# Graph layer and expert FFN on one core: sums into the aggregate two units behind, one-hot slots by step, a float16 step signal

## The edit

VectorE adds a unit's bank into the aggregate two units behind instead of one, from the other bank register, and TensorE's unit u waits for `s_acc` of u + 1 instead of u. The one-hots get three sets of slots, chosen by the step's place in the ring, and lie in an unused part of `raw`; the first unit of a step waits for matmuls of the unit two back, a further unit in the same step for those of the unit just ahead. The step signal becomes a 1x1 float16 matmul instead of a 128x1 float32 one. ScalarE applies relu to step 0 before it copies step 1, and VectorE does the units of step 0 before the adds of step 1. TensorE runs 24 float16 matmuls of 128x512 into an unused bank before the edges. `keep_warm` is only moved up.

```diff
--- before.py
+++ after.py
@@ -38,6 +38,7 @@
     TAILP = E - NFULL * STEP
     NSTEP = NFULL + 1
     RING = 5
+    HOT_SLOT = (0, 1, 0, 1, 2)
     HALVES = 2
     HJ = J // HALVES
     ROUNDS = NSTEP // RING
@@ -107,6 +108,7 @@
         oT = at("oT", O_AGG, [KD, NP])
         raw = at("raw", O_RAW, [SRING, PIECE])
         u32 = raw[:, 2, 0:2 * BANK].rearrange("p (r n) -> p r n", r=2)
+        hots = at("hots", O_RAW + 16 * KB, [3, J, P])
 
         ea = at("ea", O_G, [RING, J, D])
         xg = at("xg", O_G + 40 * KB, [RING, J, D])
@@ -138,7 +140,6 @@
         before = sb("before", [P, P], F16)
         ones = sb("ones", [P, P], F16)
         node = sb("node", [P, NP], F16)
-        onehot = sb("onehot", [P, J, P])
         tok_i = sb("tok_i", [P, NT], I32)
         tok = sb("tok", [P, NT])
         valid = sb("valid", [P, NT])
@@ -290,7 +291,6 @@
                 sp.dma_start(raw[:, i, :].rearrange("p (k d) -> p k d", k=KD), w.rearrange("(k p) d -> p k d", p=P)
                              ).then_inc(s_w12[i], 16)
 
-
             def load_gu(e, q):
                 for half, w in enumerate((w_gate, w_up)):
                     sp.dma_start(raw[:, q % SRING, :].rearrange("p (k t c) -> p k t c", k=KD, t=2)[:, :, half, :],
@@ -467,15 +467,17 @@
 
             act.wait_ge(s_turned, 1)
             to_psum(0, 0, 1)
+            relu(0, 1)
+            to_psum(1, 1, 1)
             with act.Fori(0, ROUNDS - 1) as i:
                 for r in range(RING):
-                    to_psum((r + 1) % RING, i * RING + (r + 1), i + 1 + (r + 1) // RING)
-                    relu(r, i * RING + (r + 1))
-            for r in range(RING):
+                    to_psum((r + 2) % RING, i * RING + (r + 2), i + 1 + (r + 2) // RING)
+                    relu((r + 1) % RING, i * RING + (r + 2))
+            for r in range(RING - 1):
                 g = NSTEP - RING + r
-                if g + 1 < NSTEP:
-                    to_psum((r + 1) % RING, g + 1, ROUNDS, J if g + 1 < NFULL else 1)
-                relu(r, g + 1, J if g < NFULL else 1)
+                if g + 2 < NSTEP:
+                    to_psum((r + 2) % RING, g + 2, ROUNDS, J if g + 2 < NFULL else 1)
+                relu(r + 1, g + 2, J if g + 1 < NFULL else 1)
 
             for i, w in enumerate((W1_h, W2_h)):
                 act.wait_ge(s_w12[i], 16)
@@ -639,11 +641,11 @@
             dve.memset(ids_i[:, 1, :], NOWHERE).then_inc(s_padids, 1)
             dve.memset(x_sb[:, NT - 1, :], 0.0).then_inc(s_padx, 1)
             fresh(dve.memset(first[:, :], 0.0))
-            fresh(dve.memset(ps[:, 0, :], 0.0))
+            fresh(dve.memset(ps[:, 0:2, :], 0.0))
             settled()
 
             dve.sem_inc(s_acc, 1)
-            dve.sem_inc(s_seg, J)
+            dve.sem_inc(s_seg, 2 * J)
 
             def moments(c):
                 fresh(dve.bn_stats(stats[:, c, :], x_sb[:, c, :]))
@@ -719,40 +721,48 @@
 
             unit = dve.alloc_register("unit")
             behind = dve.alloc_register("behind")
+            older = dve.alloc_register("older")
+            matmuls = dve.alloc_register("matmuls")
             dve.reg_mov(unit, 1)
             dve.reg_mov(behind, 0)
+            dve.reg_mov(older, 0)
 
             def accumulate(u):
 
-                k = dve.snap(behind, min_val=0, max_val=NT - 1)
+                k = dve.snap(older, min_val=0, max_val=NT - 1)
                 dve.wait_ge(s_seg, u * J)
                 dve.wait_ge(s_acc, u)
                 a = agg[:, bass.ds(k, 1), :].rearrange("p a d -> p (a d)")
-                b = ps[:, bass.ds((u + 1) % 2, 1), :].rearrange("p a d -> p (a d)")
+                b = ps[:, bass.ds(u % 2, 1), :].rearrange("p a d -> p (a d)")
                 dve.tensor_tensor(a, a, b, ALU.add).then_inc(s_acc, 1)
-
-            def segment(g, width=J):
+                dve.reg_mov(older, dve.snap(behind, min_val=0, max_val=NT - 1))
+
+            def segment(g, r, width=J):
 
                 lo, hi = (dve.value_load(span_v[0:1, k, bass.ds(g, 1)], min_val=0, max_val=NT - 1) for k in (0, 1))
+                dve.reg_mov(matmuls, dve.snap(unit, min_val=1, max_val=NSTEP * NT) * J)
                 with dve.Fori(lo, hi + 1) as k:
                     u = dve.snap(unit, min_val=1, max_val=NSTEP * NT)
+                    done = dve.snap(matmuls, min_val=J, max_val=(NSTEP * NT + 1) * J)
                     for j in range(width):
-                        dve.wait_ge(s_seg, u * J - (J - 1) + j)
-                        dve.tensor_tensor(onehot[:, j, :], node[:, bass.ds(k * P, P)],
+                        dve.wait_ge(s_seg, done - (J - 1) + j)
+                        dve.tensor_tensor(hots[:, HOT_SLOT[r], j, :], node[:, bass.ds(k * P, P)],
                                           dstT[:, bass.ds(g, 1), j].broadcast_to([P, P]), ALU.is_equal
                                           ).then_inc(s_hot, J // width)
                     accumulate(u)
                     dve.reg_mov(behind, k)
                     dve.reg_add(unit, unit, 1)
+                    dve.reg_mov(matmuls, u * J + 2 * J)
 
             dve.wait_ge(s_agg0, len(GROUPS))
             add(0, 0, 1)
+            dve.wait_ge(s_spanv, 1)
+            segment(0, 0)
             add(1, 1, 1)
-            dve.wait_ge(s_spanv, 1)
             with dve.Fori(0, ROUNDS - 1) as i:
                 for r in range(RING):
-                    segment(i * RING + r)
                     add((r + 2) % RING, i * RING + (r + 2), i + 1 + (r + 2) // RING)
+                    segment(i * RING + (r + 1), (r + 1) % RING)
             def split_low(i):
 
                 w, h = ((W1_l, W1_h), (W2_l, W2_h))[i]
@@ -762,14 +772,16 @@
 
             for r in range(RING):
                 g = NSTEP - RING + r
-                if g == NFULL:
-                    split_low(0)
-                segment(g, J if g < NFULL else 1)
                 if r + 2 < RING:
                     add(r + 2, g + 2, ROUNDS, J if g + 2 < NFULL else 1)
-            accumulate(dve.snap(unit, min_val=1, max_val=NSTEP * NT + 1))
-            products = dve.snap(unit, min_val=1, max_val=NSTEP * NT + 1)
-            dve.wait_ge(s_acc, products + 1)
+                if r + 1 < RING:
+                    if g + 1 == NFULL:
+                        split_low(0)
+                    segment(g + 1, r + 1, J if g + 1 < NFULL else 1)
+            units = dve.snap(unit, min_val=1, max_val=NSTEP * NT + 1)
+            accumulate(units)
+            accumulate(units + 1)
+            dve.wait_ge(s_acc, units + 2)
             dve.sem_inc(s_agg, 1)
 
             def aggregate_low(a, b):
@@ -1088,6 +1100,11 @@
                     ins = pe.matmul(o, ll, rh, start=False, stop=last, skip_group_check=True)
                 return ins
 
+            def keep_warm(n, bank=6):
+
+                for _ in range(n):
+                    pe.matmul(ps[:, bank, :], ones[:, :], node[:, 0:BANK], start=True, stop=True)
+
             pe.wait_ge(s_const, 2)
             pe.wait_ge(s_idf, 1)
             for t, bank in ((0, 4), (1, 5)):
@@ -1114,7 +1131,7 @@
                         last = turn(2 + c % 2, k * P, xn[:, c, k * P:(k + 1) * P])
                     last.then_inc(s_xnt, 1)
             pe.wait_ge(s_xntc, NT)
-
+            keep_warm(24, 2)
 
             unit = pe.alloc_register("unit")
             pe.reg_mov(unit, 1)
@@ -1124,16 +1141,16 @@
                 with pe.Fori(lo, hi + 1) as k:
                     u = pe.snap(unit, min_val=1, max_val=NSTEP * NT)
                     pe.wait_ge(s_msg, count)
-                    pe.wait_ge(s_acc, u)
+                    pe.wait_ge(s_acc, u + 1)
                     acc = ps[:, bass.ds(u % 2, 1), :].rearrange("p a d -> p (a d)")
                     parts = P if width == J else TAILP
                     for j in range(width):
                         pe.wait_ge(s_hot, u * J - (J - 1) + j)
-                        pe.matmul(acc, onehot[0:parts, j, :], ea[0:parts, r, j, :], start=(j == 0),
+                        pe.matmul(acc, hots[0:parts, HOT_SLOT[r], j, :], ea[0:parts, r, j, :], start=(j == 0),
                                   stop=(j == width - 1)).then_inc(s_seg, J // width)
                     pe.reg_add(unit, unit, 1)
 
-                pe.matmul(ps[:, 2, 0:1], ident[:, :], ident[:, 0:1], start=True, stop=True).then_inc(s_step, 1)
+                pe.matmul(ps[0:1, 2, 0:1], ones[:, 0:1], ones[:, 0:1], start=True, stop=True).then_inc(s_step, 1)
 
             pe.wait_ge(s_spanv, 1)
             with pe.Fori(0, ROUNDS - 1) as i:
@@ -1190,11 +1207,6 @@
                     pe.wait_ge(s_w12l, 2)
                 second_layer(n - 1)
             second_layer(NC - 1)
-
-            def keep_warm(n, bank=6):
-
-                for _ in range(n):
-                    pe.matmul(ps[:, bank, :], ones[:, :], node[:, 0:BANK], start=True, stop=True)
 
             keep_warm(18)
```

## The program it belongs to

```python
xn = _layernorm(x)
msg = jax.nn.relu(xn[src] + edge_attr)                      # 20000 x 512
agg = jax.ops.segment_sum(msg, dst, num_segments=1250)
h = xn + agg
h = jax.nn.relu(h @ W1 + b1) @ W2 + b2
h = xn + h
h = (h - h.mean(0)) * jax.lax.rsqrt(h.var(0) + 1e-5) * gamma + beta
x = x + h
x = x + moe(_layernorm(x), router_w, w_gate, w_up, w_down)  # 8 experts, top 2, hidden 1024
```

## Baseline

| what | value |
|---|---|
| time, median of 3 runs | 796.89 us (796.73 to 797.49) |
| the profiled execution's own time | 795.56 us |
| its span in the profile | 793.5 us |
| TensorE busy | 694.8 us (88%) |
| VectorE / ScalarE / GpSimd busy | 469.8 / 358.5 / 254.9 us |
| VectorE's unit sums, one-hots (50 to 260 us) | 33.6 us / 45.8 us |
| TensorE waiting for VectorE's one-hots | 33.0 us, 24 times, the longest 12.2 us |
| DMA | 161.80 MB, mean 204 GB/s |

### Profiler output for the unedited kernel

One profiled execution on the slowest core, in us unless ns is written; L12 is line 12 of the kernel. 1 busy time (PEld: TensorE's weight loads), 2 busy tenths in 40 slices (PEclk: granted clock), 3 DMA queues, 4 the chain that ended last, 5 costly groups with the idle time before them and its releaser, 6 DMA issues.

```text
span 793.5 us, 11863 instructions
## 1 busy us (share of the span) xinstructions
PE 694.8 (88%) x3325; PEld 542.4 (68%) x3326; DVE 469.8 (59%) x801; ACT 358.5 (45%) x406; POOL 254.9 (32%) x242
## 2 busy tenths in 40 slices
PE   0567799798998999956795999999999999999995
PEld 0433344344444888753794898989989899898993
DVE  7477688788886445866374453655546555454420
ACT  2477677776864523631233343433434345252310
POOL 1577777777710000002300511505024060331301
PEclk9879999999999999955897999999999999999998
DMA  8989999999990013172454563736628365282100
GB/s 294 361 279 399 404 402 406 403 404 402 404 348 1 16 38 107 53 263 89 126 167 153 191 204 107 245 111 211 197 85 271 110 215 168 99 268 68 54 1 33
DMA packets 72592, 161.80 MB, mean 204 GB/s; under 512 B 6361, under 2 KB 39145, under 8 KB 67576
## 3 DMA queue, kind: packets, MB, share of 16 engines
q1 hardware_dynamic: 51808, 98.52, 34.8%
q0 software_dynamic: 17888, 57.63, 20.1%
q10 hardware_dynamic: 2872, 5.37, 2.0%
HBM read 148.63 MB, written 13.51 MB: 204 GB/s over the span
## 4 chain that ended last, share of the span: by engine, by line
PE 63%; POOL 12%; DVE 8%; DMA 7%; issue 6%; ACT 3%; DVEq 1%; ACTq 0%; SPq 0%; POOLq 0%
PE ps L1084 17%; PE ps L1088 17%; PE ps L1086 17%; POOL xg L357 12%; PE ps L1132 6%; DMA xg<-xn_rows,srcT 4%; PE ps L1078 3%; DVE gu_l L871 1%; DVE stats L649 1%; PE ps L1227 1%; DMA rows<-x_rows,slot_i 1%; DMA raw<-in_L_ffn_w_down_dram 1%; DMA x_sb<-in_x_dram 1%; DVE dn_l L871 1%; DMA xn_rows<-xn 1%
## 5 line engine op out<-in xcount | busy, mean ns | idle before, releaser
L1132 PE MATMUL ps<-ea,onehot 128*128 128x512 f32 (+1 forms) x386 | 182.4, 621 | 33.3 <-DVE onehot L741 33.0
L357 POOL DMA_INDIRECT xg<-xn_rows,srcT x157 | 149.9, 955 | 69.4 <-issue 46.0
L1084 PE MATMUL ps<-rT_h,gu_h 128*128 128x352 f32 x512 | 166.8, 326 | 4.6 <-ACT act_m L559 4.6
L1088 PE MATMUL ps<-rT_h,gu_l 128*128 128x352 f32 x512 | 166.6, 325 | 0.0
L1086 PE MATMUL ps<-rT_l,gu_h 128*128 128x352 f32 x512 | 166.0, 324 | 0.0
L1132 PEld LDWEIGHTS ps<-ea,onehot 128*128 128x128 f32 (+1 forms) x386 | 72.5, 196 | 113.0 <-issue 102.8
L398 POOL DMA_INDIRECT out_dram<-y_sb,target x24 | 25.8, 1075 | 296.7 <-DVE y_sb L973 293.7
L717 DVE TENSOR_TENSOR ea<-ea,ps 128x1024 f32<-128x1024 f32 (+1 forms) x79 | 92.3, 1210 | 23.4 <-ACT ps L461 23.3
L461 ACT COPY ps<-xg 128x1024 f32<-128x1024 f32 (+1 forms) x79 | 77.5, 1006 | 59.0 <-DMA xg<-xn_rows,srcT 40.9
L1084 PEld LDWEIGHTS ps<-rT_h,gu_h 128*128 128x128 f32 x512 | 97.2, 190 | 6.1 <-ACT act_m L559 4.8
L1088 PEld LDWEIGHTS ps<-rT_h,gu_l 128*128 128x128 f32 x512 | 98.3, 192 | 0.0
(11 more groups left out here) (189 smaller groups left out, 857.5 us busy)
## 6 DMA issues: line engine op xcount, KB each, us to landing
ea<-in_edge_attr_dram SPq DMA_DIRECT2D x39, 1024.0 KB, 8.0
raw<-in_L_ffn_w_gate_dram SPq DMA_DIRECT2D x32, 512.0 KB, 4.2
raw<-in_L_ffn_w_up_dram SPq DMA_DIRECT2D x32, 512.0 KB, 5.6
raw<-in_L_ffn_w_down_dram SPq DMA_DIRECT2D x32, 512.0 KB, 4.3
xg<-xn_rows,srcT POOLq DMA_INDIRECT x157, 8.0
x_sb<-in_x_dram SPq DMA_DIRECT2D x3, 768.0 KB, 6.7
xn_rows<-xn ACTq DMA_DIRECT2D x3, 768.0 KB
out_dram<-x_sb SPq DMA_DIRECT2D x1, 2304.0 KB
```

The costliest lines, as they stand in the source:

```text
L357: pool.indirect_dma_start(xg[0:parts, g % RING, j, :], None, xn_dram[:, :], bass.IndirectOffsetOnAxis(ap=srcT[0:parts, g, j:j + 1], axis=0 ...
L1084: pe.matmul(o, lh, rh, start=first, stop=False, skip_group_check=True)
L1088: ins = pe.matmul(o, ll, rh, start=False, stop=last, skip_group_check=True)
L1132: pe.matmul(acc, onehot[0:parts, j, :], ea[0:parts, r, j, :], start=(j == 0), stop=(j == width - 1)).then_inc(s_seg, J // width)
```

## A guess before measuring

GpSimd's gathers and DMA were taken to pace the edge stage's first two thirds, TensorE its end from 190 us. Stops +7, backlog +1, signal and slot -3, warm-up and first step -1: about +4, so 801 us (795.5 to 806.5).

## Timing with the edit

New time over old: 1.016, so slower.

| | before | after |
|---|---|---|
| time, median of 4 runs | 797.19 us (796.73 to 798.45) | 810.87 us (807.78 to 813.81) |
| ratio | | 1.016, 95% interval 1.0127 to 1.0192 |
| the profiled execution's own time | 795.56 us | 813.81 us |
| its span | 793.5 us | 811.7 us |
| last unit sum of the edge stage starts at | 251.41 us | 270.00 us |

The change made the kernel 1.6% slower by the ratio, and 13.7 us by the medians. The profiled execution of after is the slowest of its four. The whole difference of the spans (18.2 us) lies ahead of the last unit sum (18.6 us); behind it the two kernels run alike.

The account below looks back on a forecast made before the run.

Parts of the forecast that it names:

- Mechanism: In a two-unit step the second unit's fourth one-hot waits for TensorE's first unit, and TensorE waits for the sum behind it.
- Size of one stop: Between the units of a two-unit step TensorE stops 1.4 us: one-hot 0.3, sum 0.69, waits about 0.4.
- Number of stops that count: Five two-unit steps behind 190 us cost 7 us; two ahead of it add perhaps 1 us of backlog.
- The tail, from step 28 on: Edge stage from 190 us, 12 steps, five with two units: stops add 7 us, 3 us is saved.
- The saving by the float16 signal: In the last 12 steps of the edge stage, lighter signal and ready slot together save perhaps 0.25 us a step, 3 us.
- The ready slot: Hand-over after a two-unit step: about 0.47 us of the next one-hot waiting for TensorE, counted within the 3 us saved.
- VectorE's lead lost after a crossing: After a two-unit step's stop, VectorE's adds 2.35, one-hots 0.95 and sum 0.69 make about 3.9 us a step.
- Warm-up and earlier first step: They quicken steps under GpSimd's pace, in the edge stage's earlier part; 1 us of saving was allowed.

## Looking back

### Why the kernel became slower, and where the prediction's sum was too small

**The main cause.** TensorE's unit u now waits for a sum that VectorE issues behind the four one-hots of the same unit, and in a step of two units the second's fourth one-hot waits for TensorE to finish the first. TensorE therefore stops in the middle of each of the nine steps of two units, which take 9.0 us instead of 7.1 us where nothing else holds them up. With nothing but the sum issued ahead of the one-hots the kernel took 798.77 us, where the kernel before took 798.31 us on the same chip (ratio 1.0007, 0.9989 to 1.0024), and those steps took 7.16 us. With the sums and slots alone, and none of the rest of the change, it took 810.87 us (ratio 1.0148), with the other three parts alone 797.56 us (0.9992).

Point by point, what was forecast (about 4 us slower, 801 us, in a range that ended at 806.5) and what came (13.7 us slower, 810.87 us):

- **Mechanism: right.** The forecast named this stop: fourth one-hot, then the sum, then TensorE. In the trace the fourth one-hot starts at 204.43 us, the sum at 204.89, the next unit at 205.86.
- **Size of one stop: somewhat low.** It was put at 1.4 us, out of the one-hot, the sum and 0.4 us of waits. From start to start the first unit takes 5.27 us; two units in one piece took 7.10 us and one 3.66, so a unit without a stop adds 3.44 us. The stop is 5.27 - 3.44 = 1.83 us. The one-hot and the sum were sized rightly, and the waits came to about 0.85 us instead of 0.4: without a stop the second unit would have started at 200.59 + 3.44 = 204.03 us, the fourth one-hot starts 0.40 us behind that, 0.17 us pass between it and the sum, and 0.28 us from the sum's end to TensorE's start. The Trainium skill says on this (Perfetto Trace Analysis, Tensor Engine Instruction) that the reported end of a matmul is an estimate from its size, and that its semaphore goes out only when PSUM has acknowledged the writes. The rows fit this in one respect: a unit's record is 3.69 us long where units follow one another 3.44 us apart, so the idle time that the rows show, 1.58 us, is less than the 1.83 us by starts. Stops are better measured from start to start; when the semaphore goes out no row shows.
- **Number of stops that count: this step failed most.** The forecast counted the five stops behind 190 us, where TensorE already set the end of the stage, and put 1 us to two more ahead, because GpSimd's gathers paced that part before. There are four more between step 12 and 190 us, and the pace left no room for them. From the start of step 12 on there are 27 full steps, nine of them with two units. At GpSimd's 1.25 us a gather they need 27 x 5.0 = 135 us of data. TensorE's work before was 18 x 3.66 + 9 x 7.10 = 130 us, and 134 us with the 0.4 to 0.6 us that the step behind a two-unit step took longer in eight of nine cases. With the stops it is 18 x 3.72 + 9 x 9.0 = 148 us, well over the pace. From the start of step 12 to that of step 28 this stretch, put at 1 us, took 6.2 us more than before (table below). Not all of that is the stop: without it the stretch still varied by 1 to 2 us, and after spent about 1.6 us more in step 12 than the 9.0 us of a two-unit step, as the granted clock averaged only 0.72 there (112 to 118 us).
- **The tail, from step 28 on: too small by half.** The forecast there was 7 us for the stops less 3 us saved, 4 us. It took 8.0 us more. Five steps of two units at 1.9 us more make 9.5 us, and the shorter steps behind them give back 1.1 us. In this stretch the kernels with the stop and those without it stand clearly apart:

| kernel (one trace each) | stop | start of step 12 to start of 28, us | start of step 28 to last signal, us |
|---|---|---|---|
| before | no | 81.9 | 61.0 |
| signal, warm-up and first steps alone | no | 84.0 | 61.5 |
| sum ahead of the one-hots | no | 83.1 | 62.7 |
| sums and slots alone | yes | 88.0 | 68.6 |
| without the warm-up | yes | 85.4 | 69.1 |
| after | yes | 88.1 | 69.1 |

- **What a stop sets off through the ring: not in the forecast.** Steps 12 to 39 took 142.9 us before and 157.1 us after. Before, TensorE's starts of steps 19, 21 and 27 were late by 5.0 us in all for gathered rows. After, those waits are gone, and waits of 4.5 us in all stand ahead of steps 16, 17, 21 and 25, behind late loads of edge attributes: so hardly any of the stops were hidden in the old waits. A late step signal makes the load five steps on late: the signal of step 13 at 126.95 us, a load of 8.72 us, VectorE's add and one-hots, and the start of step 17 at 140.28 us form one chain. Steps 13 to 16, of one unit each, took 140.28 - 123.32 = 16.96 us, 4.24 us a step, where TensorE by itself needs 3.72.
- **The saving by the float16 signal: failed.** 0.25 us a step, 3 us in all, were put down for it and the ready slot. The signal itself saved nothing that shows: one-unit steps take 3.72 us with it and 3.66 us with the float32 one, and with the signal, the warm-up and the first steps alone the time did not move (0.9992, 0.9982 to 1.0001). The forecast read a one-unit step before as 3.80 us for a unit of 3.68; from signal to signal it took 3.66 us, so that room was not there.
- **The ready slot: failed too, and its row was misread.** The 0.47 us between a two-unit step and the next was put down to a one-hot that waits for TensorE. In the rows of before VectorE has no idle time there; the next one-hot stands in its queue behind the sum and two adds, which themselves stand behind the late fourth one-hot (start, us, engine, line, operation, idle before):

```profile
205.16 0.29 DVE L741 TENSOR_TENSOR onehot<-node,dstT 128x128 f32 x1 [0.56 <-PE ps L1132]
205.60 0.69 DVE L732 TENSOR_TENSOR agg<-agg,ps  x1
206.21 2.34 DVE L717 TENSOR_TENSOR ea<-ea,ps 128x1024 f32<-128x1024 f32 x2
208.47 0.89 DVE L741 TENSOR_TENSOR onehot<-node,dstT 128x128 f32 x4
```

  Behind the last two-unit step, where VectorE has no adds left, the next step took 3.66 us with the same single set of slots. After the change the step behind a two-unit step mostly took 3.72 to 3.79 us instead of 4.20, and the pair 12.8 us instead of 11.3, but the slots are not the cause: with the same slots and the sum ahead of the one-hots that step took 4.25 to 4.78 us. The likely reason is the stop itself, in which VectorE catches up with TensorE; that was not tried by itself. With the stop taken out, what is left of the change made no difference that can be told: 1.0007 (0.9989 to 1.0024).
- **VectorE's lead lost after a crossing: right for one step, too long beyond it.** About 3.9 us a step was forecast behind a stop, since adds, one-hots and sum follow one another on VectorE. The lead is gone in the next step: its sum was done at 209.35 us, and TensorE started at 209.65, 0.30 us later, about the 0.28 us that pass between a sum and the matmul that waits for it. In the tail these next steps took 3.78, 4.21, 3.79, 3.74 and 3.72 us, and a further one-unit step 3.72 or 3.73 us.
- **Warm-up and earlier first step: near nothing.** In the trace of after the 24 matmuls ran from 33.1 to 38.4 us, the granted clock fell to 0.50 ahead of 42 us, and the first unit, at 43.04 us, took 6.00 us against 5.22 us before, though it began 1.5 us earlier. Without the warm-up the kernel took 808.57 us (807.27 to 814.09), which does not differ clearly from 810.87. The Trainium skill says (TensorE: Matmul & The Clock Gate, HAM oscillation — how this bites in real kernels) that a wait for data between stretches of matmuls lets the engine throttle again, so that the next stretch starts cold. The windows agree: TensorE did nothing between 38.4 and 43.0 us, and the clock was at 0.50 when the first unit began (us, busy us of PE, PEld, DVE, ACT and POOL, clock, DMA share, GB/s):

```profile
34.00:38.00 4.00, 4.00 (x20) 1.83 (x19) 0.00 (x0) 0.81 (x1) 3.05 (x4) 1.00 1.01 397
38.00:42.00 4.00, 0.44 (x3) 0.00 (x0) 3.14 (x6) 2.43 (x3) 2.84 (x3) 0.86 0.92 315
42.00:44.00 2.00, 0.96 (x1) 0.50 (x2) 1.06 (x3) 2.00 (x3) 1.67 (x2) 0.50 0.71 223
```

- **What stays open.** Step 12 starts 4.4 us later in the profiled execution of after than in that of before. The kernels with the stop differ there (110.12 us without the warm-up, 112.99 us with the sums and slots alone), and the runs of after spread over 6 us. In these first steps one-unit steps too wait for the sum behind the one-hots when data comes late; how much of the lag is that and how much the granted clock, which was at half in several of these steps, was not separated. With the sum ahead of the one-hots it was 1.1 us, in one trace. How much the loop through the ring costs by itself was not tried apart from the stops either.

### What to carry to other kernels

When a wait is moved to a later event of an in-order engine, look at what that engine has in its queue ahead of the event: here a sum that was ready for long stood behind a one-hot that waited for the very engine that the sum held up. Issue first what has no wait of its own. And before a cost is left out because another engine paces that stretch, add up the new work of the stretch against that pace: with 134 us of work under a pace of 135 us, hardly any of the new stops could be free. A ring that is refilled on the consumer's signal then passes the delay on to its own loads.

### What was not expected of the hardware

- The 1x1 float16 matmul behind each step was no cheaper to the step than the two-pass 128x1 float32 one: its own records are 0.16 us and 0.08 us of weight load, those of the float32 one twice 0.25 us and twice 0.19 us, but a one-unit step took 3.72 us against 3.66 us from signal to signal. It stayed so when only one half of the change was made: 3.73 us with the signal, the warm-up and the first steps alone, and 3.67 us with the sums and slots alone, which keep the float32 signal. Why was not shown. Here the lengths of small records did not add up to the time that they held the engine.
